# A graph network's kernel with its prologue in another order: first x's parts in h's buffers, degrees stored by ScalarE's queue, W2's rounding inside the first step

### What is the reference?

```python
qk = x @ Wqk; q, k = split(qk)
w = (1/16) * mask * einsum('bid,bid->bi', q, einsum('bij,bjd->bid', adj, k * mask))
x = layernorm(x + softmax(w, axis=1)[:, :, None] * (x @ Wv))

def conv(x, W, b):            # H = (adj != 0), w = first row of adj
    Dn = 1 / einsum('nce,ne->nc', H, w); Be = 1 / H.sum(axis=1)
    return Dn * (H @ (Be * (H^T @ (x @ W^T)))) + b
h = layer_norm(relu(conv(x, W1, b1)), gamma, beta)
x = layernorm(x + conv(h, W2, b2) + x)
```

### Which lines change?

The first group's x is rounded into the buffers of h (h_hi, h_lo), which nothing uses yet, so the parts of group 1's x can be made before the first group's products are done. ScalarE's queue stores the first degrees. The low part of W1 is made by GpSimd; GpSimd makes the low part of group 1's x only after the softmax row of group 0 is written, and ahead of that group's mask product. W2 is centred by VectorE, rounded by ScalarE and its low part made by VectorE inside the first step; TensorE waits for it and for cbeta at the third hidden block. TensorE's warm-up has 20 transposes, not 28. The beta and mean products use banks 6 and 7. On VectorE x1_bias stands ahead of g_scale.

```diff
@@ -131,6 +131,9 @@
         wv_raw = y[:, 0, 0:2, :]
         w2_c = u
 
+        xt_first = (h_hi[:, 0:DC, :], h_lo[:, 0:DC, :])
+        xt_parts = (xt_hi[:], xt_lo[:])
+
         ps = ctx.enter_context(nc.psum_tensor("ps", [P, 8, 512], F32))
         ps_flat = ps[:].rearrange("p a b -> p (a b)")
         ps_t = ps[:, 0:2, :]
@@ -147,6 +150,7 @@
         W1_BANK = (4, 5, 6, 7)
         W2_BANK = (4, 5, 4, 5)
         LAST_BANK = (2, 3, 0, 1)
+        BETA_BANK, MEAN_BANK = 6, 7
         ps_first_s = ps[:, 4, :].rearrange("p (g n) -> p g n", g=GR)
         ps_last_q = ps[:, 7, :].rearrange("p (g n) -> p g n", g=GR)
         ps_end = ps[:, 4:6, :].rearrange("p a (b d) -> p (a b) d", d=D)
@@ -210,8 +214,9 @@
 
             def spread_dn(n):
 
-                sp.wait_ge(s["dn_ready"], n.n + 1)
-                sp.dma_start(dn_dram[n.n], dn[:]).then_inc(s["dn_stored"], 16)
+                if n.n:
+                    sp.wait_ge(s["dn_ready"], n.n + 1)
+                    sp.dma_start(dn_dram[n.n], dn[:]).then_inc(s["dn_stored"], 16)
                 sp.wait_ge(s["dn_stored"], 16 * (n.n + 1))
                 wait(sp, s["gp_ready"], n.n)
                 sp.dma_start(dn_rows[:], dn_dram[n.n].partition_broadcast(P)).then_inc(s["dn_rows_loaded"], 16)
@@ -268,7 +273,7 @@
 
             def warm_up():
                 pe.wait_ge(s["ident_ready"], 1)
-                for i in range(28):
+                for i in range(20):
                     nc.tensor.transpose(ps[:, 7, (i % 4) * P:(i % 4 + 1) * P], ident[:], ident[:])
 
             def m_product():
@@ -282,9 +287,8 @@
             def w2_mean():
                 pe.wait_ge(s["consts_ready"], 1)
                 pe.wait_ge(s["w2g_ready"], 1)
-                pe.wait_ge(s["w_ready"], 1)
                 for hc in range(HC):
-                    mm = nc.tensor.matmul(ps[:, 4, 0:D], ones_mean[:], w2_g[:, hc, :], start=hc == 0,
+                    mm = nc.tensor.matmul(ps[:, MEAN_BANK, 0:D], ones_mean[:], w2_g[:, hc, :], start=hc == 0,
                                           stop=hc == HC - 1)
                 mm.then_inc(s["w2mean_done"], 1)
 
@@ -293,11 +297,11 @@
                 pe.wait_ge(s["vec_loaded"], 16)
                 for hc in range(HC):
                     col = vec_cols[:, 2 * HC + hc:2 * HC + hc + 1]
-                    mm = nc.tensor.matmul(ps[:, 5, 0:D], col.to_broadcast([P, P]), w2_raw[:, hc, :], start=hc == 0,
+                    mm = nc.tensor.matmul(ps[:, BETA_BANK, 0:D], col.to_broadcast([P, P]), w2_raw[:, hc, :], start=hc == 0,
                                           stop=hc == HC - 1)
                 mm.then_inc(s["w2beta_done"], 1)
 
-            def t_product(n):
+            def t_product(n, xt=xt_parts):
 
                 pe.wait_ge(s["xt_lo_ready"], n.n + 1)
                 wait(pe, s["r1_ready"], n.n * GR)
@@ -307,7 +311,7 @@
                     for co in range(DC):
                         mm = split_product(ps_t[:, co, :],
                                            (m_hi[:, c, co * P:(co + 1) * P], m_lo[:, c, co * P:(co + 1) * P]),
-                                           (xt_hi[:, c, :], xt_lo[:, c, :]), c == 0, c == DC - 1)
+                                           (xt[0][:, c, :], xt[1][:, c, :]), c == 0, c == DC - 1)
                 mm.then_inc(s["t_done"], 1)
 
             def s_product(n, o):
@@ -337,11 +341,11 @@
                 pe.wait_ge(s["prow_ready"], n.n + 1)
                 nc.tensor.transpose(ps_p, p_row[:], ident[0:GR, 0:GR]).then_inc(s["pcol_done"], 1)
 
-            def v_product(n, ks=ALL):
+            def v_product(n, ks=ALL, xt=xt_parts):
                 for k in ks:
                     for c in range(DC):
-                        mm = split_product(ps_v[:, k, :], (xt_hi[:, c, k * N:(k + 1) * N],
-                                                           xt_lo[:, c, k * N:(k + 1) * N]),
+                        mm = split_product(ps_v[:, k, :], (xt[0][:, c, k * N:(k + 1) * N],
+                                                           xt[1][:, c, k * N:(k + 1) * N]),
                                            (wv_hi[:, c, :], wv_lo[:, c, :]), c == 0, c == DC - 1)
                     if k % 2:
                         mm.then_inc(s["v_done"], 2)
@@ -350,10 +354,6 @@
 
                 pe.wait_ge(s["gp_ready"], g.n + 1)
                 wait(pe, s["u0_ready"], g.n * GR)
-                if g.n == 0:
-                    pe.wait_ge(s["cbeta_ready"], 1)
-                    pe.wait_ge(s["w2c_ready"], 1)
-                    pe.wait_ge(s["w1_lo_ready"], 1)
                 for k in range(GR):
                     pe.wait_ge(s["x1_ready"], g.n * GR + k + 1)
                     for c in range(DC):
@@ -365,6 +365,11 @@
                 for hc in hcs:
                     if hc == 2:
                         wait(pe, s["f_ready"], g.n * GR)
+                    if g.n == 0 and hc == 0:
+                        pe.wait_ge(s["w1_lo_ready"], 1)
+                    if g.n == 0 and hc == 2:
+                        pe.wait_ge(s["cbeta_ready"], 1)
+                        pe.wait_ge(s["w2c_ready"], 1)
                     for c in range(DC):
                         if hc == 0:
                             pe.wait_ge(s["zt_lo_ready"], g.n * DC + c + 1)
@@ -458,13 +463,13 @@
             first = Group(0, 0)
             warm_up()
             m_product()
-            t_product(first)
+            t_product(first, xt_first)
             g_product(first)
             s_product(first, ps_first_s)
             pe.wait_ge(s["wv_lo_ready"], 1)
-            v_product(first, (0,))
+            v_product(first, (0,), xt_first)
             w_transpose(first)
-            v_product(first, (1, 2, 3))
+            v_product(first, (1, 2, 3), xt_first)
             p_transpose(first)
             w2_beta()
             w2_mean()
@@ -487,10 +492,11 @@
 
         @block.scalar
         def _(act):
-            def xt_high(m):
+            def xt_high(m, o=xt_hi[:]):
                 act.wait_ge(xt_loaded[m.par], 16 * (m.half + 1))
-                wait(act, s["v_done"], m.n * GR)
-                nc.scalar.copy(xt_hi[:], xt_in[:, m.par]).then_inc(s["xt_hi_ready"], 1)
+                if m.n > 1:
+                    act.wait_ge(s["v_done"], m.n * GR)
+                nc.scalar.copy(o, xt_in[:, m.par]).then_inc(s["xt_hi_ready"], 1)
 
             def t_copy(n):
                 act.wait_ge(s["t_done"], n.n + 1)
@@ -564,6 +570,8 @@
                 if old:
                     final_norm(old)
                 hidden(g, 0)
+                if g.n == 0:
+                    w2_high()
                 if m:
                     gp_high(g)
                 softmax_exp(n)
@@ -578,10 +586,15 @@
                 x1_apply(n)
                 u_copy(g, (2, 3))
 
+            def w2_high():
+                act.wait_ge(s["w2c_ready"], 1)
+                act.wait_ge(s["consts_ready"], 1)
+                nc.scalar.copy(w2_hi[:, :, 0:D], w2_c[:]).then_inc(s["w2_hi_ready"], 1)
+
             act.dma_start(wqk_raw, wqk_t).then_inc(s["wqk_loaded"], 16)
             act.dma_start(wv_raw, wv).then_inc(s["wv_loaded"], 16)
             first = Group(0, 0)
-            xt_high(first)
+            xt_high(first, xt_first[0])
             for c in range(DC):
                 act.wait_ge(s["m_done"], c + 1)
                 nc.scalar.copy(m_hi[:, c, :], ps[:, M_BANK[c], 0:D]).then_inc(s["m_hi_ready"], 1)
@@ -590,6 +603,9 @@
             t_copy(first)
             act.wait_ge(s["w1_loaded"], 16)
             nc.scalar.copy(w1_hi[:], w1_raw).then_inc(s["w1_hi_ready"], 1)
+            act.wait_ge(s["dn_ready"], 1)
+            act.dma_start(dn_dram[0], dn[:]).then_inc(s["dn_stored"], 16)
+            xt_high(Group(0, 1))
             softmax_exp(first)
             act.wait_ge(s["w2_loaded"], 16)
             act.wait_ge(s["vec_loaded"], 16)
@@ -597,13 +613,9 @@
                 ins = nc.scalar.activation(w2_g[:, hc, :], w2_raw[:, hc, :], ACT.Copy,
                                            scale=vec_cols[:, HC + hc:HC + hc + 1])
             ins.then_inc(s["w2g_ready"], 1)
-            xt_high(Group(0, 1))
             act.wait_ge(s["w2beta_done"], 1)
-            nc.scalar.mul(cbeta[:], ps[:, 5, 0:D], 0.5).then_inc(s["cbeta_ready"], 1)
+            nc.scalar.mul(cbeta[:], ps[:, BETA_BANK, 0:D], 0.5).then_inc(s["cbeta_ready"], 1)
             x1_apply(first)
-            act.wait_ge(s["w2c_ready"], 1)
-            act.wait_ge(s["consts_ready"], 1)
-            nc.scalar.copy(w2_hi[:, :, 0:D], w2_c[:]).then_inc(s["w2_hi_ready"], 1)
             step(Group(0, 0), Group(0, 1), Group(0, 2), None, None)
             step(Group(0, 1), Group(0, 2), Group(0, 3), Group(0, 0), None)
             for it in range(1, NG // 2 - 1):
@@ -625,9 +637,9 @@
         def _(dve):
             V = nc.vector
 
-            def xt_low(m):
+            def xt_low(m, parts=xt_parts):
                 dve.wait_ge(s["xt_hi_ready"], m.n + 1)
```

(39 more changed lines are left out.)

### Where does the old version spend its time?

One profiled execution on the slowest core, in us unless ns is written; L12 is line 12 of the kernel. 1 busy time (PEld: TensorE's weight loads), 2 busy tenths in 40 slices (PEclk: granted clock), 3 DMA queues, 4 the chain that ended last, 5 costly groups with the idle time before them and its releaser, 6 DMA issues. The chain is left out here.

```text
span 407.5 us, 8053 instructions
## 1 busy us (share of the span) xinstructions
PE 394.4 (97%) x2704; PEld 357.5 (88%) x2704; DVE 336.3 (83%) x1098; ACT 283.5 (70%) x499; POOL 216.9 (53%) x200
## 2 busy tenths in 40 slices
PE   8899999999999999999999999999999999999893
PEld 7788989999898999989899998989999898999681
DVE  3576888897988889798988979798897979887875
ACT  3458576867859586785958678595868859585672
POOL 1563566565546656554665655556565555644122
PEclk9999999999999999999999999999999999999998
DMA  8821507151241615134161513415160341411102
GB/s 253 306 78 27 180 3 207 54 159 48 84 176 54 206 54 166 41 103 158 54 206 55 165 43 92 168 54 206 54 194 13 116 144 54 154 54 27 52 1 104
DMA packets 19489, 44.50 MB, mean 109 GB/s; under 512 B 4340, under 2 KB 4468, under 8 KB 19444
## 3 DMA queue, kind: packets, MB, share of 16 engines
q1 hardware_dynamic: 19160, 43.20, 32.1%
q10 hardware_dynamic: 288, 0.79, 0.6%
HBM read 35.56 MB, written 8.42 MB: 108 GB/s over the span
## 5 line engine op out<-in xcount | busy, mean ns | idle before, releaser
L266 PE MATMUL ps<-w_hi,h_lo 128*128 128x258 f32 x256 | 73.9, 289 | 0.0
L266 PE MATMUL ps<-w_hi,h_hi 128*128 128x258 f32 x256 | 73.0, 285 | 0.0
L266 PE MATMUL ps<-w_lo,h_hi 128*128 128x258 f32 x256 | 72.2, 282 | 0.0
L979 POOL TENSOR_TENSOR q<-sq 128x512 f32<-128x512 f32 x31 | 42.3, 1365 | 42.1 <-ACT sq L514 42.1
L266 PE MATMUL ps<-zt_hi,w_lo 128*128 128x512 f32 x128 | 53.6, 419 | 0.0
L507 ACT ACTIVATE h<-ps,vec_cols 128x512 f32<-128x512 f32 x64 | 43.8, 685 | 13.4 <-PE ps L266 11.8
L968 POOL TENSOR_TENSOR u_lo<-u,u_hi 128x512 fp32r<-128x512 f32 x28 | 36.2, 1291 | 29.8 <-ACT u_hi L521 25.4
L266 PE MATMUL ps<-zt_hi,w_hi 128*128 128x512 f32 x128 | 50.7, 396 | 0.0
L266 PE MATMUL ps<-zt_lo,w_hi 128*128 128x512 f32 x128 | 50.5, 395 | 0.0
L721 DVE TENSOR_TENSOR h_lo<-h,h_hi 128x512 fp32r<-128x512 f32 x64 | 44.1, 688 | 5.8 <-ACT h_hi L510 5.6
L266 PEld LDWEIGHTS ps<-w_lo,h_hi 128*128 128x128 f32 x256 | 48.8, 191 | 0.0
(11 more groups left out here) (118 smaller groups left out, 1115.5 us busy)
## 6 DMA issues: line engine op xcount, KB each, us to landing
xt_in<-in_xt SPq DMA_DIRECT2D x16, 512.0 KB, 7.5
x_in<-in_x SPq DMA_DIRECT2D x16, 512.0 KB, 6.8
out_x<-y SPq DMA_DIRECT2D x15, 512.0 KB, 2.6
at_in<-in_adj_t SPq DMA_DIRECT2D x16, 256.0 KB, 5.0
a_in<-in_adj SPq DMA_DIRECT2D x16, 256.0 KB, 5.2
mask_in<-in_nodemask SPq DMA_DIRECT2D x16, 256.0 KB, 5.9
dn_rows<-dn_dram SPq DMA_DIRECT2D x16, 256.0 KB, 4.2
f<-in_w_t SPq DMA_DIRECT2D x2, 512.0 KB, 8.9
```

The lines of the kernel that those rows point to most:

```text
L266: mm = nc.tensor.matmul(o, w[a], m[b], start=first and j == 0, stop=last and j == 2)
L979: Q.tensor_tensor(q1[:, half, :], sq[:, 2 * half, :], sq[:, 2 * half + 1, :], ALU.add).then_inc(s["q1_ready"], 1)
```

### How fast was the old version?

| | |
|---|---|
| time, median of 3 runs | 409.8 us (409.39 to 409.85) |
| the profiled execution's own time | 409.26 us |
| its span | 407.5 us, granted clock 0.996 |
| TensorE matmul busy | 394.4 us (97%) |
| VectorE busy | 336.3 us (83%) |
| ScalarE busy | 283.5 us (70%) |
| GpSimd busy | 216.9 us (53%) |
| mean of the first 60 us: PE, DVE, ACT, POOL busy in 5 us | 4.66, 3.23, 2.88, 2.27 us |

### Faster or slower?

About level: a run takes 0.37% less time than it did.

| | before | after |
|---|---|---|
| median | 409.62 us (409.39 to 409.85, 6 runs) | 407.97 us (407.78 to 408.40, 6 runs) |
| profiled execution | 409.26 us, span 407.5 us | 408.40 us, span 406.6 us |

The ratio is 0.9963 with a 95% interval of 0.9953 to 0.9973: 1.65 us by the medians. The two profiled executions are only 0.86 us apart, since the one of before is faster than all six timed runs of its kernel, and the one of after is as slow as the slowest of its six.

The account below looks back on a forecast made before the run. TensorE was taken to bound the kernel, both early and in the steady steps. Removed waits of 0.45 + 0.75 + 0.64 = 1.84 us took 409.8 to 408.0 us, range 407.2 to 409.2.

Parts of the forecast that it names:

- The dot products on VectorE follow the scores at once: First group: with W1's rounding on GpSimd, the dots and the w_col transpose start about 0.45 us earlier.
- The softmax row is no longer held up by GpSimd: Before the second transpose: GpSimd holds back until the row is written, removing TensorE's 0.64 us wait, about 0.75 with issue latency.
- The wait for tt: Next scores: the 0.64 us wait for ScalarE's tt goes, as W2's rounding moves behind the first hidden block.
- the rest of the kernel holds no slack that gives time back: Steady steps after the first 40 us: bound by TensorE, so its early shift carries through to all that comes later.
- W2's rounding fits into the first step: Behind the first hidden block: h_lo still comes in time for W2's product, and VectorE's half of the rounding also fits.
- the shorter warm-up gains nothing: Start of the kernel: fewer warm-up transposes save no time, as the first product waits for x's low part.
- The next x's high part: On ScalarE, now ahead of the exponential: it waits for its load, which may cost 0.1 us.
- gp came 0.26 us later than before: Forecast for gp: dn_rows comes earlier, but the norm's chain on VectorE and GpSimd, moved up too, sets gp's time.

### Why was the prediction right in its time, and where its steps were wrong?

The change made the kernel faster by 1.65 us, 409.62 to 407.97. The main cause is that TensorE, which bounds the kernel, waits less for other engines between 14 and 28 us: 0.47 us and not 0.89 for w_col (the column of weights that VectorE makes from the scores), nothing and not 0.64 us for p_row (the softmax row), and nothing and not 0.64 us for tt (ScalarE's copy that the next scores need). It reaches the second set of scores 1.76 us earlier in the trace (26.52 against 28.28 us) and ends 0.88 us earlier. That is all that the two traced executions differ by (409.26 against 408.40); the other half of the 1.65 us between the medians is in no trace of this pair. The timed runs suggest that it comes with the shorter warm-up.

Two parts of the change carry the beginning together: the low part of W1 taken off VectorE, and the shorter warm-up. As ratios to the kernel before on the same chip, the changed kernel took 0.9963, with W1's low part back on VectorE 0.9981, with 28 warm-up transposes again 0.9991, and the kernel before with only the shorter warm-up 0.9998. The second step is clear of the noise, the first hardly (0.9972 to 0.9990 against 0.9953 to 0.9973).

The forecast was 408.0 us from three terms of 0.45, 0.75 and 0.64 us and nothing else. Its time was right, but two of its statements were wrong. Their errors are of opposite sign and of about the same size, and that they cancel is luck.

- The dot products on VectorE follow the scores at once, 0.45 us: the mechanism was right, and between the two traces the transpose of w_col came 0.34 us earlier. Put back alone, W1's low part on VectorE cost 0.7 us by ratio, but only some 0.16 us between the scores and that transpose in the trace.
- The softmax row is no longer held up by GpSimd, 0.75 us: p_row took 0.27 and not 1.31 us, and its transpose waited for nothing. Both terms together are 0.97 us at that transpose (19.06 against 18.09) where 1.2 had been forecast. The forecast took for granted that the next t product (x times M) can follow. With W1's low part on GpSimd and the mask product held back, and nothing else changed in the kernel before, that product came 2.09 us after the mean product and not 1.54, and the time did not move (ratio 1.0004). The first x's parts in h's buffers, which let the next x be rounded early, are the likely reason why the gain is kept; they were not tried alone.
- The wait for tt, 0.64 us: right. TensorE gained 0.73 us between the first z product (gp times x) and the w_col transpose of the first step (1.04 to 1.77 us ahead).
- Wrong: that the rest of the kernel holds no slack that gives time back, and that W2's rounding fits into the first step. h_lo (the low part of a hidden block) did come in time for W2's product, as estimated. But the next t product waits for xt_lo, the next x's low part, at the end of the same chain of ScalarE and VectorE, and that was only 0.62 us earlier. Of 1.77 us of lead 1.22 were left at the next z product and 0.96 at the one after. With W2's rounding put back ahead of the step nothing was lost there (0.91 us, then 0.90), so it is the move that gives back. The traces show two parts. ScalarE works without a gap from the first hidden block to the last h_hi, and that stretch is 0.95 us longer (7.24 us against 6.29 before, and 6.29 with the rounding put back ahead). And the third h_lo took 1.52 us and not 0.69 beside GpSimd's sum of squares, which itself took 2.16 us and not 1.28 beside W2's low part on VectorE; that cost VectorE's chain a further 0.2 us. With W2's low part on GpSimd, the residual and xt_lo started at the same times within 0.03 us, but there too GpSimd's work slowed h_lo (1.43 us). ScalarE's part was not moved by itself, so the split between the two is read from the traces and not shown by a run.
- Wrong: that the shorter warm-up gains nothing since the first t product waits for x's low part. In the trace that was read, where the product of Wqk started at 6.05 us behind 28 transposes, TensorE waited 0.40 us for M's low part, which VectorE made right behind x's. In three other executions with 28, the product of Wqk started at 6.98 to 7.47 us, and the first t product at 9.0 to 9.5, not at 8.3 to 8.4. In the changed kernel, 28 transposes cost over 1 us by ratio: by their medians, five of eleven runs were 0.85 us faster than the kernel before, like the traced pair, and six no faster at all.

The forecast of 1.84 us thus left out a loss of 0.8 us in the first steps and a gain from the warm-up of about that size. Two smaller statements of it came out otherwise at no cost. The next x's high part did wait for its load (1.51 us on ScalarE), but was done just as the exponential could start. And gp came 0.26 us later than before (23.39 against 23.13 us), behind the norm's bias that now stands ahead of it, but TensorE did not wait for it.

What stays open: the terms do not add, as each wait hides part of another; the fall of the lead from 1.22 to 0.96 us has no wait named in the trace; that the shorter warm-up makes the half of the gain that the traced pair lacks is argued from the timed runs; and the profiled execution of after is 0.4 us above its median (408.40 against 407.97) for a reason that its trace does not show.

### What carries over to other kernels?

A trace is one execution: where an engine's rows get faster at a moment that differs by execution, ask what the rows behind it would do with the late case, not only with the one seen. An operation moved off the critical path still takes its place in a chain; follow that chain to its last product that the bounding engine needs (here xt_lo of the next group), and not only to the nearest one, and look at what the operation slows on the engine beside it. Two changes that look worthless alone can pay together when one removes the wait in which the gain of the other was lost.

### What did the runs show of the hardware?

- The same 128x128 transposes took 421 ns at the start and 272 ns later, with the change between 4 and 5 us in one execution and between 7 and 8 us in two others, though TensorE had been busy without a gap from 1.52 us on in all three. The windows show a granted clock of 1.00, the 2.4 GHz level, throughout these stretches, so here the durations have to be read and not that column. The Trainium skill, page "TensorE: Matmul & The Clock Gate", Part 1 (The HAM clock gate), says that the array starts at 1.2 GHz and goes to 2.4 GHz after being busy, and that the number of slow matmuls varies between runs of one kernel. These traces agree with that variation; that the slow transposes ran at the lower level, their clock column does not show.
- An operation of VectorE with two SBUF inputs takes longer beside GpSimd: one h_lo took 1.32 us and not 0.68 while GpSimd made gp_lo and began its sum of squares, another 1.52 and not 0.69 beside that sum. GpSimd loses too: the sum took 2.16 us in after, beside W2's low part and h_lo on VectorE, and 1.28 before. The Trainium skill, page "GPSIMD Engine Reference", section Specifications, names contention with VectorE for SBUF where VectorE has two SBUF inputs; the numbers agree.
- The 4x128 scaling that makes p_row, 0.27 us where GpSimd was idle or started after it, ended 0.07 to 0.08 us after the GpSimd operation beside it in five places: at 18.91 us after 18.84, and 35.09 after 35.01, in before; at 34.27 after 34.20 in after; at 34.75 after 34.67 with W2's low part on GpSimd; at 19.27 after 19.19 with 20 transposes in the kernel before. It was held for the rest of that operation and not only slowed.
- The store of the first degrees (2 KB) landed 5.5 us after its issue at 13.00 us from ScalarE's queue, and 6.1 us after its issue at 13.15 us from SyncE's; the read-back of the degrees was issued at 18.51 and 19.28. Loads kept the DMA engines busy meanwhile (in after 96% or more until 18 us, 4% in the microsecond behind it), and the other queue did not take 2 KB past them.
